# GpSimd's gathers in a graph layer: waiting for the sum two chunks back in place of four

## The edit

GpSimd waits, before the eight gathers of late chunk c, for the sum of chunk c - 2 in place of that of chunk c - 4. The number of gathers, their buffers and all other waits stay. Chunks 0 and 1 can still be gathered before any sum; before, chunks 0 to 3 could.

```diff
 SPLIT = 7
 SLOTS = 4
+LEAD = 2
 HALF = TILES // 2
...
                     u = c % UNROLL
                     if c >= UNROLL:
                         pool.wait_ge(gathered[u], (v * LATE_STEPS + c // UNROLL) * (16 * TILES))
-                    pool.wait_ge(chunk_product, v * LATE + c + 1)
+                    pool.wait_ge(chunk_product, v * LATE + c + 1 + UNROLL - LEAD)
                     pool.sem_inc(gathers_begun, 1)
                     for j in range(TILES):
                         nc.gpsimd.indirect_dma_start(
```

## The program it belongs to

```python
seg = lambda v: jax.ops.segment_sum(v, dst, num_segments=n)
xs = x[src]
deg_w = jnp.maximum(seg(edge_weights), 1.0)
deg_c = jnp.maximum(seg(jnp.ones_like(edge_weights)), 1.0)
norm = edge_weights / jnp.sqrt(deg_w[src] * deg_w[dst])
gcn = seg(norm[:, None] * xs) @ Wgcn + bgcn
sage = x @ Wsage_s + seg(xs) / deg_c[:, None] @ Wsage_n + bsage
agg_w = seg(edge_weights[:, None] * xs)
gin = ((1.0 + gin_eps) * x + agg_w) @ Wgin + bgin
gconv = x @ Wgc1 + agg_w @ Wgc2 + bgc
eop = seg(edge_weights[:, None] * jax.nn.relu(xs + edge_attr)) @ Wedge + bedge
out = layernorm(x + einsum('k,knd->nd', weights, stack([gcn, sage, gin, gconv, eop])))
```

## Where the time went without the edit

| what | value |
|---|---|
| time, median of 3 runs | 2093.53 us (2086.62 to 2097.66) |
| profiled execution, its own time | 2082.05 us |
| its span | 2080.3 us |
| granted TensorE clock, mean | 0.866 of full speed |
| TensorE matmul busy | 1431.4 us (69%) |
| VectorE busy | 1292.3 us (62%) |
| GpSimd busy | 1265.7 us (61%), 1138.8 of them L572 in 1184 gathers |
| ScalarE busy | 327.7 us (16%) |
| DMA | 60 GB/s over the span |
| chain that ended last | TensorE 47%, "issue" 30%, VectorE 10%, GpSimd 2% |

### One profiled run, no edit

One profiled execution on the slowest core, in us unless ns is written; L12 is line 12 of the kernel. 1 busy time (PEld: TensorE's weight loads), 2 busy tenths in 40 slices (PEclk: granted clock), 3 DMA queues, 4 the chain that ended last, 5 costly groups with the idle time before them and its releaser, 6 DMA issues.

```text
span 2080.3 us, 25749 instructions
## 1 busy us (share of the span) xinstructions
PE 1431.4 (69%) x7381; PEld 1249.6 (60%) x7381; DVE 1292.3 (62%) x2980; ACT 327.7 (16%) x491; POOL 1265.7 (61%) x1330
## 2 busy tenths in 40 slices
PE   2000566767777877778788777787787888887676
PEld 1000455657666666667676666666676767676566
DVE  5846265756556666666665656566666666665567
ACT  3848133320000000000000000000000000000003
POOL 6664646666666666666666666666666666666660
PEclk9999986868888889988898988888888888898797
DMA  5111133322222222222222222222222222222232
GB/s 100 25 25 33 39 124 102 110 78 72 54 55 53 53 54 68 56 54 54 64 56 54 54 54 54 54 53 54 65 60 53 54 54 66 54 54 54 53 75 66
DMA packets 86852, 125.61 MB, mean 60 GB/s; under 512 B 28796, under 2 KB 38763, under 8 KB 85463
## 3 DMA queue, kind: packets, MB, share of 16 engines
q0 software_dynamic: 41984, 45.50, 13.3%
q1 hardware_dynamic: 43109, 78.08, 11.9%
q10 hardware_dynamic: 1650, 1.04, 0.3%
HBM read 121.09 MB, written 3.42 MB: 60 GB/s over the span
## 4 chain that ended last, share of the span: by engine, by line
PE 47%; issue 30%; DVE 10%; another core or an unknown queue 7%; DVEq 2%; POOL 2%; ACT 1%; SPq 1%; DMA 1%; POOLq 0%
PE psum L1299 30%; PE psum L1278 14%; POOL ring L572 2%; PE psum L1331 2%; DVE ring L1092 2%; DVE sums L1081 1%; DVE attr L951 1%; DVE early L990 1%; DVE node_hot L1001 1%; DVE ring L1086 1%; PE psum L1360 1%; DMA ring<-node_table,e_src 1%; DVE early L986 1%; PE psum L1361 1%
## 5 line engine op out<-in xcount | busy, mean ns | idle before, releaser
L572 POOL DMA_INDIRECT ring<-node_table,e_src x1184 | 1138.8, 962 | 695.9 <-issue 326.1
L1299 PE MATMUL psum<-table_hi,node_hot 128*128 128x462 f32 x1792 | 734.5, 410 | 97.4 <-issue 96.4
L1299 PE MATMUL psum<-table_lo,node_hot 128*128 128x462 f32 x1792 | 724.0, 404 | 79.1 <-issue 79.1
L1299 PEld LDWEIGHTS psum<-table_hi,node_hot 128*128 128x128 f32 x1792 | 373.7, 209 | 161.5 <-issue 117.6
L1299 PEld LDWEIGHTS psum<-table_lo,node_hot 128*128 128x128 f32 x1792 | 373.0, 208 | 154.4 <-issue 113.1
L1278 PE MATMUL psum<-ring 128*128 128x120 f32 x2368 | 338.8, 293 | 173.0 <-issue 129.7
L1278 PEld LDWEIGHTS psum<-ring 128*128 128x128 f32 x2368 | 307.8, 204 | 202.8 <-issue 158.6
L986 DVE TENSOR_TENSOR early<-psum,digit_hot 128x455 f32<-128x455 f32 x256 | 155.4, 627 | 414.1 <-remote 322.5
L1001 DVE TENSOR_TENSOR node_hot<-early,psum 128x1792 fp32r<-128x1792 f16 x128 | 257.9, 2015 | 5.8 <-DMA early<-key_rows 3.9
L661 ACT ACTIVATE ring<-attr 128x512 f32<-128x512 f32 x148 | 93.5, 632 | 843.2 <-issue 506.3
L1081 DVE TENSOR_TENSOR sums<-sums,psum 64x40 f32 (+1 forms) x684 | 134.6, 197 | 56.2 <-issue 32.1
(11 more groups left out here) (160 smaller groups left out, 681.4 us busy)
## 6 DMA issues: line engine op xcount, KB each, us to landing
attr<-in_edge_attr SPq DMA_DIRECT2D x73, 512.0 KB
ring<-node_table,e_src POOLq DMA_INDIRECT x1184
src_all<-in_src SPq DMA_DIRECT2D x8, 1024.0 KB
early<-key_rows SPq DMA_DIRECT2D x32, 256.0 KB
early<-in_edge_attr SPq DMA_DIRECT2D x64, 128.0 KB
early<-in_edge_attr SPq DMA_DIRECT2D x16, 256.0 KB
early_x<-degree_rows SPq DMA_DIRECT2D x2, 1568.0 KB
early_x<-in_x,early_idx POOLq DMA_INDIRECT x128
```

Of the source, the lines that this page charges most:

```text
L572: nc.gpsimd.indirect_dma_start(out=feat[:, u, j, D:BLOCK], out_offset=None, in_=table, in_offset=bass.IndirectOffsetOnAxis(ap=e_src[:, c + ...
L1299: last = nc.tensor.matmul(pick_ps[k % 2], node_hot[:, k, a], part[:, a * SPLIT:(a + 1) * SPLIT].rearrange("p b c -> p (b c)"), start=a == ...
```

## On the chip

About level: a run takes 0.35% more time than it did.

| | before | changed |
|---|---|---|
| time, median of 32 runs each | 2090.13 us (2082.18 to 2104.8) | 2099.58 us (2088.21 to 2108.06) |
| ratio, 95% interval | | 1.0035 [1.002, 1.005] |
| profiled execution, its span | 2080.3 us | 2095.5 us |
| chain that ended last | TensorE 47%, "issue" 30%, VectorE 10%, GpSimd 2% | "issue" 32%, VectorE 17%, TensorE 15%, GpSimd 12% |

The ratio is 0.35%, about 7 us, as is the difference of the means (7.2 us); the medians differ by 9.5 us. The two profiled executions differ by 15.2 us, since the one of before is 8 us under its median and that of the changed kernel 2 us. So no difference of a few us between these two traces can be trusted alone.

A forecast was written before the change was run, and what follows sets the result against it. The prediction took TensorE to bound the half-turn, with the change only delaying gathers: 0.3 us x 32 = 10 us plus 2 us at the start, 2093.5 + 12 = 2105 us, range 2062 to 2165 us.

The forecast's parts named there:

- TensorE bounds the half-turn: Main part, four chunks every 48.3 us: TensorE sets the pace, as the chain is 47% TensorE and 30% "issue".
- Chunks 63 and 64 come 1 to 3 us late: Main part: with one unnamed 3 us wait of GpSimd in between, both chunks' gathers land 1 to 3 us late for VectorE.
- 0 to 1 us of it remains per half-turn, 10 us in all: Main part: late gathers cost 0 to 1 us per half-turn, taken as 0.3 us x 32 = 10 us.
- A few us more at the start: Start: chunks 2 and 3 are no longer gathered ahead, which costs a few us, taken as 2 us.
- 10 + 2: Whole kernel: 10 us lost over 32 half-turns plus 2 us at the start, added to 2093.5 us.
- The way to the other side: Half-turns: if gathers slow TensorE's issue, new gaps return 1 us each, about 32 us, giving 2062 us; faster by over 0.5%: 0.26.

## Looking back

### Why the prediction was right in direction and wrong in size

**The main cause.** The late chunks are the 148 whose rows GpSimd gathers from the node table; four of them are a half-turn. Each is gathered, added by VectorE, passed through ScalarE's relu and summed by TensorE, and GpSimd may begin one once the sum of the chunk four back (changed: two back) has ended. The lead of the gathers is the time from a chunk's first gather to its relu. The change does two things of opposite sign. With chunks 4 to 147 waiting for the sum two back and the start left as it was, the kernel lost 0.79% [0.52, 1.06], about 16 us. The whole change, which holds back chunks 2 and 3 too, lost 0.35% [0.20, 0.50], about 7 us, and in a second timing nothing (0.9994 [0.998, 1.0008], where the kernel before took 2078.58 us and not 2090.13 us). So the start gives an estimated 9 to 18 us back (estimated, since these ratios come from separate timings), where the prediction had it cost 2 us.

The loss comes from GpSimd's lead. Its gathers pace the turns, so the time is when the last gather ends plus the rest behind it. Before, the lead is 32 to 41 us; with the sum two back it is 12 to 20 us. Giving it up is paid by a GpSimd that stands still, for the most part once: with only the last 16 chunks waiting two back, one wait of 14.97 us stood before the first of them, that half-turn took 60.6 us against 48.3 us, and the kernel lost 0.30% [0.15, 0.44], about 6 us, since the rest behind the last gather was some 10 us shorter. With chunks 20 to 147 two back it lost 0.63% [0.40, 0.87], about 13 us; whether the part beyond 6 us is a small price per half-turn or the other chip is open. Chunks 0 to 19 two back alone moved nothing (1.0006 [0.9993, 1.002]).

**"TensorE bounds the half-turn" was wrong.** The prediction took the chain (47% TensorE) as the sign that TensorE bounds, though it had summed GpSimd's own work and pauses to the whole 48.3 us. Two runs on one chip show it. In both the first relu came 22 us earlier, at 250.4 and 251.3 us. With chunks 2 and 3 held back alone GpSimd still began chunk 4 at 278.7 us, against 279.7 us before, and the time stayed (1.0008 [0.9989, 1.0026]). With 24 memsets, about 7 us in all, between the gathers of chunks 1 and 2, and all waits as before, GpSimd began chunk 4 at 264.2 us, and the time fell by 0.61% [0.39, 0.83]. A head start of VectorE and TensorE alone is worth nothing; with one of GpSimd beside it the time falls. With seven gathers per chunk in place of eight the kernel took 1919.28 us, ratio 0.9247, and a half-turn fell by 4.9 us, four gathers' worth. Nor are GpSimd's pauses before the change waits for TensorE: in 81 of the 92 over 1 us (chunks 20 to 143) the sum that it asks for had ended before the pause began.

The gathers also slow engines that don't wait for them. GpSimd gathers in rows of eight or of sixteen without a pause. Before, from 450 to 1990 us, TensorE is idle in "issue" (stretches over 0.2 us) for 0 to 7% of the first 9 us of such a row, and for 40%, 46% and 62% of the next three stretches of 3 us, which only the 32 rows of sixteen reach. In the changed kernel the rows of sixteen fall on other chunks, and the shares are 0 to 3%, then 15%, 23% and 58%. One example: before, TensorE issues slowly from about 1001 to 1014.2 us, the end of a row of sixteen, and GpSimd stands still from 1011.16 to 1015.21 us; in the changed kernel it does so from about 1044 to 1049.1 us, and GpSimd stands still from 1046.25 to 1050.12 us. That a gap in the gathers is what lets the others go on was tested at the start alone: the memsets moved the end of the products of the node features ahead of the late chunks, seen by VectorE's memset behind them, from 262.86 us to 240.29 us. In the turns it is read from the traces and was not tested by itself.

**"Chunks 63 and 64 come 1 to 3 us late" was right for one of the two.** In the changed kernel VectorE waited 1.52 us for the gathers of chunk 64 and not for those of chunk 63. From 450 to 2000 us it waited 135.6 us for gathers in 47 cases, 2.9 us each. The landing after the last of eight gathers was estimated at 2 us. The gathers of chunk 64 ended at 1036.25 us and VectorE used them at 1037.90 us, 1.65 us later and 2.59 us after the start of the last one. The Trainium skill, DMA: Bandwidth & Descriptors, section Anatomy of one DMA, gives about 2.0 us as the fixed cost, setup and completion, of a DMA that GpSimd issues. The two measured times lie on either side of it.

**"0 to 1 us of it remains per half-turn, 10 us in all" was near in size by luck.** With the start left as it was it measured 16 us, and it is not made of 32 small losses from late gathers: the pace over chunks 20 to 144 was 48.4 us a half-turn with these chunks two back, 48.3 us with only the first 20 two back and 48.5 us before. The profile shown above of the changed kernel is the exception. There it was 49.2 us, GpSimd stood still for 10.1 us a half-turn against 9.3 us before, and chunk 144 came 25.2 us late; in the second timing the same kernel had 48.4 us, stood still for 9.2 us and lost nothing. Why the first execution has the slower pace stays open, and with it how the 7 us measured there split between the pace and the lost lead.

**"A few us more at the start" had the wrong sign.** It was put at +2 us. The first relu came 22 us earlier. TensorE and ScalarE crawled through the node part (the products of the node features, ahead of the late chunks) while 32 gathers followed one another, and with 16 they got free at 235 us. This is the term that made the sum too large: 10 + 2 was forecast, while the runs show a loss of about 16 us without the changed start and 7 us or nothing with it. Its worth hangs on the rest. With chunks 2 and 3 alone held back these gathers come behind the first sum, chunk 4 starts no earlier, and nothing is gained. Where the later chunks wait two back as well, GpSimd must wait for the sums anyway, and earlier sums count: chunk 4 began at 282.4 us, against 295.4 us with the start left as it was.

**The way to the other side was half right.** It said that the gathers slow TensorE's issue and that new gaps might give 32 us back. The issue gaps of TensorE did fall by 79.5 us (299.7 to 220.2), more than supposed. It gave nothing, since TensorE does not set the pace, and waits for VectorE and ScalarE took their place: 127.1 us in the three largest groups, against 24.7 us in the two largest before. With the sum three back in place of two the kernel was faster than before (0.9946 [0.9929, 0.9963], four runs): the first relu came at 262.0 us, the rest behind the last gather was 40.0 us, and VectorE waited for no late gather in the turns. Which of these makes the gain was not tested.

### What to carry to other kernels

An engine whose work and pauses add up to the whole period can be the one that sets the pace even if nobody is seen to wait for its data; take away one unit of its work to find out, and, since that may relieve the others too, give a head start to one engine at a time. A change of how far a producer runs ahead is priced at its two ends, the idle time where the lead is given up and the rest behind the last item, before it is priced per step. Parts of such a change need not add up (1.0006 and 1.0063 against 0.9994, on two chips), so time the whole beside them, on the same chip.

### What the runs showed of the hardware

- While GpSimd's indirect DMAs follow one another with 0.30 us between them, TensorE and ScalarE, which wait for none of them, can all but stop, though not at once: in the node part they kept their pace for the first 14 us of a row of 32 gathers, then ScalarE stood idle for 14.18 us and 8.06 us. In the turns of the kernel before TensorE's slow issue begins about 9 us into a row (40 to 62% of the time from there on, 0 to 7% before it); in the changed kernel it is 15 to 58%, against 0 to 3%. A gap of about 7 us freed them (in the run with the memsets), as did the end of the gathers. No run shows what it is that they lack. The Trainium skill, Runtime: NRT & Kernel Launch, section Instruction fetch mechanics, holds that prefetch is sequential and hidden, and that it is branches that make an engine wait for it. The node part is straight code, so by that no fetch would hold it up; the traces neither show that a fetch is the cause nor rule it out.
- GpSimd stands still for 2.1 to 4.2 us before the gathers of about three chunks in four, where the sum it waits for had mostly ended before: 282.3 us in 97 waits before the change. With seven gathers per chunk the pauses were of the same size (2.56 to 3.56 us in the half-turn shown). Their cause stays open.
